# A decoder layer on one core: the first feed-forward tile dealt into the last row's second attention, the opening reordered, the end stored by token blocks

## The chip, the core and the metric

The kernel runs on one core of a Trainium2 chip. The metric is the device time of one launch in microseconds (us), the median of several runs. A difference of 0.3% is about what its measurement can tell from none.

## What is computed

One post-norm decoder layer for eight rows (b = 8) of 256 tokens with 256 features, all in float32:

```
x = layernorm(x + attn(x))          # gated slot attention, 4 heads, 64 slots, a recurrence over tokens
x = layernorm(x + xattn(x, ctx))    # retention, 16 heads of 16, rotary factors, decay mask, silu gate
x = layernorm(x + ffn(x))           # gelu(x w1 + b1) w2 + b2, hidden width 1024

q, k = swish(x Wq), swish(x Wk);  v = x Wv
f = log_sigmoid(x Wf) / 8;  s = 1 - exp(f)
hk = hk * exp(f) + k s;  p = softmax(q hk / 8);  hv = hv * exp(f) + s v;  o = p hv
attn = (o * rsqrt(mean(o^2) + 1e-5) * g_norm_w) Wo

q, k = rope(query W_Q), rope(ctx W_K);  v = ctx W_V
ret = (q k^T * decay_mask) v;  ret = (ret - mean) / sqrt(var + 1e-5)
xattn = (ret * silu(query g_w^T + g_b)) out_w^T + out_b
```

## The kernel before

TensorE multiplies in three passes: each operand is split in an upper part (`...h`, rounded, made mostly by ScalarE, L705) and a lower part (`...l`, the rest, made by VectorE, L1026, or GpSimd, L1355), and a product is upper by upper, upper by lower, lower by upper. A projection (`project`, L450) is therefore 12 matmuls of 256 columns.

The work is in **four stages that overlap by an order written out by hand**, one list for each engine: `p` (first projections of a row), `a` (first attention), `b` (second attention) and `c` (its second half). `step(p, a, b, c)` (PE L563, ACT L900, DVE L1217, POOL L1420) interleaves four rows, one in each stage; the rows are handed on by semaphores. Order of the whole: an opening with rows 0 and 1, in which the gate of all eight rows (`forget(n)`, L318, L708, L1033) is put between the operations of row 0; `step(2, 1, 0, None)`; a loop of `step(i, i-1, i-2, i-3)` for i = 3 to 7; `step(None, 7, 6, 5)`, here called the late step; `step(None, None, 7, 6)`, here called the last step; and the feed-forward over four tiles of 512 tokens (two rows each).

In the feed-forward, `ffn_up(n, f)` (L659) makes 128 of the 1024 hidden features (6 matmuls of 512 columns), ScalarE applies Gelu (L1006) and splits the upper part (L1009), VectorE the lower (L1026), and `ffn_down(n, f)` (L667) adds their share of the output (12 matmuls of 256 columns). ups run three ahead of downs. The last row's layer norm for stage b is finished inside tile 0 (L687 to L692).

What the change and the prediction touch:

- Loads all go through SP's queue in the order of L255 to L311. W2's region holds the first-stage weights, so W2 is loaded last (L307), after the loads of `xres` (L303, waits for x1 of row 6) and `cT` (L305).
- `split_ffn_weights` (L894, ACT) makes W1h and W2h in the last step; GpSimd makes W1l and W2l (L1432).
- `a_exp` (L796, ACT) feeds `a_decayed` (L1103, DVE), which feeds PE's `a_paT` (L416). PE's `b_scores` (L507) waits for `qxT` (L856).
- `b_norm`, `b_norm2` (POOL L1390, L1397) raise 16 + 16 values to the power -1/2; `a_rstd` (L1378) does it for 2 values of the first layer norm; `a_x1` (ACT L787) and PE's `b_x1T` (L481) wait for it.
- `layer_norm_stats`, `layer_norm_apply` (DVE L1060, L1069) and `ffn_rstd` (POOL L1476) end each tile; L1334 adds the residual; L310 stores 512 KB for each tile.
- The banks of PSUM: ups use 0 to 3, downs 4 and 5, the last row 6 and 7. SBUF: W1h, W2h and `hid` lie in `work_a`, `hidh`, `hidl`, `x2b` in `work_c`, x2Th, yF and xo in `work_b`, so the feed-forward can begin only when both attentions of the last row have let go of these.

```
step(None, B - 1, B - 2, B - 3)
step(None, None, B - 1, B - 2)
...
pe.wait_ge(s_wl, 2)
pe.wait_ge(s_x2T, B - 1)
ffn(0, last_row=B - 1)
with pe.Fori(1, NT) as n:
    ffn(n)
```

Of the kernel before, what the change touches and what calls it, by code (L numbers as in the profile page):

```python
# [36 lines left out]
def decoder_kernel(nc, x_tok, x_feat, c_feat, wq, wk, wv, wf, gcol, wo, rq, rk, rv, gw, gb, ow, ob,  # L37
# [21 lines left out]

    def split_weight(name, at, start=0, width=D):  # L60
        return (nc.alloc_sbuf_tensor(name + "h", [P, KK, width], F32R), over(name + "l", [P, KK, width], F32R, at, start))
# [29 lines left out]
    def split_tile(name, at=None):  # L91
        lower = over(name + "l", [P, KK, T], F32R, at) if at else nc.alloc_sbuf_tensor(name + "l", [P, KK, T], F32R)
        return nc.alloc_sbuf_tensor(name + "h", [P, KK, T], F32R), lower
# [6 lines left out]
    fh, fl = (nc.alloc_sbuf_tensor(n, [P, PACK], F32R) for n in ("fh", "fl"))  # L100
# [33 lines left out]
    SCORES = (4, 5, 6, 1)  # L134
    Sb = [work_c[:, (7 + n) * PACK:(8 + n) * PACK] for n in range(3)] + [work_b[:, 7 * PACK:8 * PACK]]
# [13 lines left out]
    W1h, W2h = over("W1h", [P, KK, F], F32R, "work_a"), over("W2h", [P, NF, D], F32R, "work_a", 4 * PACK)  # L149
    W1l, W2l = over("W1l", [P, KK, F], F32R, "W1"), over("W2l", [P, NF, D], F32R, "W2")  # L150
    x2Th, x2Tl = over("x2Th", [P, B, PACK], F32R, "work_b"), over("x2Tl", [P, B, PACK], F32R, "f_all")
    HR = 4
    hid = over("hid", [P, HR, TT], F32, "work_a", 8 * PACK)
    hidh, hidl = (over(name, [P, HR, TT], F32R, "work_c", n * HR * TT) for n, name in enumerate(("hidh", "hidl")))
    x2b = over("x2b", [P, 4, D], F32, "work_c", 8 * PACK)
    yF, xo = (over(name, [P, 4, D], F32, "work_b", (B + 2 * n) * PACK) for n, name in enumerate(("yF", "xo")))
# [7 lines left out]
    s_w_o, s_w_kv, s_w_b, s_w_f = sem("w_o"), sem("w_kv"), sem("w_b"), sem("w_f")  # L164
# [4 lines left out]
    s_half, s_wo, s_ow, s_rvm, s_rv = sem("half"), sem("wo_scaled"), sem("ow_scaled"), sem("rv_mean"), sem("rv_centred")  # L169
# [67 lines left out]

    def narrow(b, g, c, hh):
        o = g * D + (2 * c + hh) * MA
        return bank[b][:, o:o + MA]  # L240
# [11 lines left out]
    with block:  # L252
        @block.sync
        def _(sp):
# [34 lines left out]
            for w, src in ((W1, w1), (B1, b1), (B2, b2)):  # L289
                sp.dma_start(w[:], src).then_inc(s_w_f, 16)  # L290
# [16 lines left out]
            sp.dma_start(W2[:], w2).then_inc(s_w_f, 16)  # L307
            with sp.Fori(0, NT) as n:
                sp.wait_ge(s_xo, 4 * n + 4)
                sp.dma_start(out[n], xo[:]).then_inc(s_out, 16)  # L310
            sp.wait_ge(s_out, 16 * NT)  # L311

        @block.tensor
        def _(pe):
# [153 lines left out]
            def b_k(i):  # L468
# [3 lines left out]
                if isinstance(i, int) and i == 0:  # L472
                    pe.wait_ge(s_mz, B)
                    pe.wait_ge(s_az, B)
                project(bank[7], cT2, RKV2, s_bkp)

            def b_v(i):
                pe.wait_ge(s_q, rows(i + 2))
                project(bank[6], cT2, RKV2, s_bvp, 1)
# [9 lines left out]
            def b_gate(i):  # L489
                pe.wait_ge(s_vb, i + 1)  # L490
                project(bank[6], x1T, RQG2, s_bgp, 1)

            def b_kxT(i):
                transposes(bank[1], kx, s_kx, i + 1, s_kxTp)

            def b_qxT(i):
                pe.wait_ge(s_kxT, i + 1)
                transposes(bank[1], qx, s_qx, i + 1, s_qxTp)
# [8 lines left out]
            def b_scores(i, units):  # L507
# [7 lines left out]
                if n1 >= RS:  # L515
                    pe.wait_ge(s_Sb, NR * i + n1 - RS + 1)
                for g in range(KK):
                    for n in units:
                        c, r = n // 4, slice(32 * (n % 4), 32 * (n % 4) + 32)
                        last = mm(bank[SCORES[n % RS]][:, g * T:(g + 1) * T], kxT[r, g, c, :], qxP[r, g, c, :, :], start=True, stop=True)  # L520
# [38 lines left out]
            def b_x2T(i, b=3):  # L559
                pe.wait_ge(s_PT, 2 * rows(i + 3))  # L560
                transposes(bank[b], x2.ap().rearrange("p c d -> p (c d)"), s_x2, NC * (i + 1), s_x2Tp)

            def step(p, a, b, c):  # L563
                late = a is None
# [26 lines left out]
                if c is not None:  # L591
                    b_project(c)
                if b is not None:
# [4 lines left out]
                if p is not None:  # L598
# [19 lines left out]
                if a is not None:  # L618
                    b_k(a)
                    a_project(a)  # L620
# [16 lines left out]
            a_paT(0)  # L637
            forget(5)
# [6 lines left out]
            forget(7)  # L645
            a_onT(0)
            a_decay(1)
            b_k(0)
# [5 lines left out]
            step(None, None, B - 1, B - 2)  # L654


            xh, xl = (x.rearrange("p (n r) x -> p n r x", r=2) for x in (x2Th, x2Tl))

            def ffn_up(n, f):  # L659
                passes = [(w, x, kk) for kk in range(KK) for w, x in ((W1h, xh), (W1h, xl), (W1l, xh))]  # L660
                for m, (w, x, kk) in enumerate(passes):
                    last = mm(bank[f % HR].rearrange("p (r t) -> p r t", r=2), w[:, kk, f * P:(f + 1) * P],  # L662
                              x[:, n, :, kk * T:(kk + 1) * T],
                              start=m == 0, stop=m == len(passes) - 1)
                last.then_inc(s_hp, 1)

# [903 lines left out]
```

## Time and profile before

| | |
|---|---|
| median of 3 runs | 429.68 us (429.64 to 430.94) |
| the profiled execution | 429.53 us, of which the span of instructions is 427.7 |
| busy in the span | PE 384.9 (90%), PE weight loads 345.0, DVE 280.6, ACT 223.2, POOL 185.2 |
| mean granted TensorE clock | 0.963 of full |
| the chain that ended last | PE 75%, POOL 7%, DVE 6%, issue 6%, ACT 5% |
| TensorE clock in 40 slices | `9689999999999999999999999998696999999997` |
| TensorE busy in 40 slices | `8599798999999999999999999975769999999991` |

Engines: PE is TensorE, PEld its weight loads, DVE VectorE, ACT ScalarE, POOL GpSimd, SP the queue that issues the loads and stores. A digit of the last two rows is a slice of 10.7 us in tenths; the clock row is in tenths of full speed (its two levels are 1.2 and 2.4 GHz, so 5 is a slice at the lower one). A busy PE at the lower clock takes twice as long for the same work, so the two rows are read together. "issue" is time in which an engine waited for nothing that the profile shows.

### The profile page before, as it was taken

The page shows a single profiled execution, that of the slowest core. Times are in us where ns is not written, and L with a number is a line of the kernel's source. Part 1 is how long each engine was busy: PE and PEld are TensorE (multiplying, and loading weights), DVE is VectorE, ACT ScalarE, POOL GpSimd, SP SyncE. Part 2 cuts the span into 40 slices and gives each one's busy share as a digit, 9 for nine tenths or more (in the row PEclk, how much of TensorE's full clock was granted, in tenths as well). Part 3 has the DMA queues.
Part 4 walks back from the last instruction along what each step waited for, and adds up shares of the span by engine and source line. Part 5 has one row for each costly group of instructions (what it writes and reads, how often), then busy time and mean ns, then how long its engine had stood idle before and what let it go on. Part 6 is the DMA issues. An engine that isn't in the chain of part 4 may idle for free.

```text
span 427.7 us, 9121 instructions
## 1 busy us (share of the span) xinstructions
PE 384.9 (90%) x3416; PEld 345.0 (81%) x3416; DVE 280.6 (66%) x512; ACT 223.2 (52%) x397; POOL 185.2 (43%) x196
## 2 busy tenths in 40 slices
PE   8599798999999999999999999975769999999991
PEld 7588697898888888889888889865647988989891
DVE  3457588579777958868867967865574735373724
ACT  5669647656346454554554644631646638273630
POOL 1012333275555557358358557245866423040401
PEclk9689999999999999999999999998696999999997
DMA  7158210011001001001011000400000001001011
GB/s 228 54 177 273 94 46 5 4 30 44 2 25 49 0 25 49 0 25 49 0 25 51 0 0 1 149 2 0 0 2 2 0 2 50 2 0 49 0 49 50
DMA packets 8887, 17.21 MB, mean 40 GB/s; under 512 B 1313, under 2 KB 3233, under 8 KB 8481
## 3 DMA queue, kind: packets, MB, share of 16 engines
q1 hardware_dynamic: 8864, 16.92, 12.0%
q8 instruction: 14, 0.23, 0.2%
q14 instruction: 9, 0.07, 0.1%
HBM read 14.82 MB, written 2.10 MB: 40 GB/s over the span
## 4 chain that ended last, share of the span: by engine, by line
PE 75%; POOL 7%; DVE 6%; issue 6%; ACT 5%; POOLq 0%; DVEq 0%; ACTq 0%
PE bank L453 17%; PE bank L662 11%; PE bank L673 11%; PE bank L394 6%; PE bank L520 4%; PE bank L537 4%; POOL rr L1398 4%; PE bank L325 4%; PE bank L351 4%; PE bank L444 2%; PE bank L427 2%; PE bank L447 2%; PE bank L445 2%; DVE work_c L1163 1%; POOL rsA L1351 1%
## 5 line engine op out<-in xcount | busy, mean ns | idle before, releaser
L1026 DVE TENSOR_TENSOR hidl<-hid,hidh 128x512 fp32r<-128x512 f32 x32 | 26.0, 827 | 29.7 <-ACT hidh L1009 15.0
L1006 ACT ACTIVATE hid<-bank,B 128x512 f32<-128x512 f32 x32 | 22.0, 689 | 33.4 <-PE bank L662 33.1
L1163 DVE TENSOR_TENSOR work_c<-bank,Mask 128x512 f32<-128x512 f32 x48 | 30.2, 685 | 10.1 <-PE bank L520 9.9
L673 PE MATMUL bank<-W2h,hidh 128*128 128x256 f32 x128 | 36.1, 282 | 0.0
L673 PE MATMUL bank<-W2h,hidl 128*128 128x256 f32 x128 | 35.9, 280 | 0.0
L673 PE MATMUL bank<-W2l,hidh 128*128 128x256 f32 x128 | 35.9, 280 | 0.0
L785 ACT ACTIVATE x<-x1b,nmB,rsB 128x256 f32<-128x256 f32 x16 | 8.7, 593 | 40.8 <-POOL nmB L1376 40.8
L1355 POOL TENSOR_TENSOR cTl<-cT,cTh 128x512 fp32r<-128x512 f32 x8 | 10.2, 1279 | 45.6 <-ACT cTh L705 45.6
L662 PE MATMUL bank<-x2Th,W1h 128*128 (+1 forms) x64 | 26.3, 411 | 0.0
L662 PE MATMUL bank<-x2Tl,W1h 128*128 (+1 forms) x64 | 25.9, 405 | 0.0
L662 PE MATMUL bank<-x2Th,W1l 128*128 (+1 forms) x64 | 25.9, 405 | 0.0
L673 PEld LDWEIGHTS bank<-W2h,hidh 128*128 128x128 f32 x128 | 24.0, 188 | 0.9
L673 PEld LDWEIGHTS bank<-W2l,hidh 128*128 128x128 f32 x128 | 24.0, 188 | 0.9
L673 PEld LDWEIGHTS bank<-W2h,hidl 128*128 128x128 f32 x128 | 24.5, 192 | 0.0
L1473 POOL TENSOR_TENSOR x2b<-e_all,B 128x512 f32<-128x512 f32 x8 | 10.6, 1347 | 30.9 <-DVE yF L1334 30.9
L1395 POOL TENSOR_TENSOR rr<-rr,Half 128x16 f32<-128x16 f32 x8 | 23.7, 2959 | 0.6
L1355 POOL TENSOR_TENSOR xTpl<-xTp,xTph 128x512 fp32r<-128x512 f32 x7 | 12.0, 1719 | 26.0 <-ACT xTph L705 26.0
L1398 POOL TENSOR_TENSOR rr<-rr,Half 128x16 f32<-128x16 f32 x8 | 23.2, 2902 | 0.0
L453 PE MATMUL bank<-RQGh,x1Th 128*128 128x256 f32 x64 | 20.1, 313 | 2.4 <-DVE x1Tl L1026 2.4
L394 PE MATMUL bank<-Ident,work_a 128*128 128x128 f32 x96 | 15.2, 281 | 7.3 <-issue 5.3
L520 PE MATMUL bank<-work_c 32*128 32x256 f32 x256 | 18.3, 399 | 2.8 <-ACT qxT L856 2.2
L1009 ACT ACTIVATE hidh<-hid 128x512 fp32r<-128x512 f32 x32 | 20.2, 632 | 1.0
(230 smaller groups left out, 1381.3 us busy)
## 6 DMA issues: line engine op xcount, KB each, us to landing
work_c<-in_x_feat SPq DMA_DIRECT2D x8, 256.0 KB, 2.8
cT<-in_c_feat SPq DMA_DIRECT2D x8, 256.0 KB, 2.9
xres<-in_x_tok SPq DMA_DIRECT2D x8, 256.0 KB, 2.6
W<-in_w SPq DMA_DIRECT2D x2, 1024.0 KB, 7.3
out_rows<-xo SPq DMA_DIRECT2D x4, 512.0 KB, 2.6
xTp<-in_x_feat SPq DMA_DIRECT2D x7, 256.0 KB, 2.6
work_b<-in_rope SPq DMA_DIRECT2D x1, 1024.0 KB, 5.3
W<-in_wf SPq DMA_DIRECT2D x1, 256.0 KB, 2.7
```

The costliest lines, as they stand in the source:

```text
L394: last = tr(dst[:, o:o + P], src[:, i:i + P], Ident[:])
L453: last = mm(dst[:, c * D:(c + 1) * D], x_part[:, kk, c * P:(c + 1) * P], w_part[:, kk, n * D:(n + 1) * D], start=m == 0, stop=m == 3 * KK - 1)
L520: last = mm(bank[SCORES[n % RS]][:, g * T:(g + 1) * T], kxT[r, g, c, :], qxP[r, g, c, :, :], start=True, stop=True)
L662: last = mm(bank[f % HR].rearrange("p (r t) -> p r t", r=2), w[:, kk, f * P:(f + 1) * P], x[:, n, :, kk * T:(kk + 1) * T], start=m == 0, s ...
L673: last = mm(bank[4 + t // 2][:, (t % 2) * D:(t % 2 + 1) * D], h[:, f % HR, t * P:(t + 1) * P], w[:, f, :], start=f == 0 and t % 2 == 0 and ...
L1006: activation(hid[:, f % HR, :], bank[f % HR][:], ACT.Gelu, bias=B1[:, f:f + 1]).then_inc(s_h, 1)
L1009: activation(hidh[:, f % HR, :], hid[:, f % HR, :], ACT.Copy).then_inc(s_hh, 1)
L1026: v.tensor_tensor(dst, src, upper.bitcast(F32), ALU.subtract).then_inc(done, 1)
L1163: v.tensor_tensor(quarters(Sb[n % RS], 4), quarters(bank[SCORES[n % RS]][:], 4), causal_four, ALU.mult).then_inc(s_Sb, 1)
L1355: g.tensor_tensor(dst[:], src[:], upper[:].bitcast(F32), ALU.subtract).then_inc(done, 1)
L1395: g.tensor_tensor(rr[:, 0:HB], rr[:, 0:HB], Half[:, 0:HB], ALU.pow).then_inc(s_rr, 1)
L1398: g.tensor_tensor(rr[:, HB:], rr[:, HB:], Half[:, HB:], ALU.pow).then_inc(s_rr, 1)
```

## The change

It has five parts.

1. **Opening.** VectorE splits Wv's lower part before it waits for ScalarE's gate of row 0. On every engine the gates `forget(1)` to `forget(7)` move to other places between the operations of rows 0 and 1, and `b_k(0)` moves ahead of `a_onT(0)`. In `step(2, 1, 0, None)` PE runs `p_v(2)` where other steps have `b_project`. W1 is split in that step (ACT and POOL).
2. **Late step.** ACT waits for W2 and splits W2h after `b_kxT`, before `a_exp`; then it loads Gelu's table. POOL splits W2l after `cTl`. `b_v(7)` and `b_k(7)` move up, and `ffn_up(0, 0)` goes before `a_project(7)`. DVE runs `rope_k(7)` before `b_norm(6)`.
3. **Last step and tile 0.** They become one list: each engine's operations of tile 0 are dealt between those of row 7.
4. **Room.** W1h, W2h, hid, hidh, hidl, x2b, yF, xo and the first two x2Th get other places; hidl lies over hid, so Gelu now waits for the down product of four before. Ups of tile 0 use banks 0 and 1, later ones 0, 1, 4, 5; downs use 2 and 3, the last tile's 2, 3, 6, 7. Row 7's second half moves into tile 1. The tiles are written out, not looped.
5. **End.** In the last tile the downs of f = 5, 6, 7 are done block by block of 128 tokens, each block is normalized as it ends, and it is stored by itself (four stores of 128 KB for one of 512 KB).

The core of the diff, with its changes of tile places and semaphore names left out:

```diff
@@ SP
-            sp.dma_start(W2[:], w2).then_inc(s_w_f, 16)
-            with sp.Fori(0, NT) as n:
+            sp.dma_start(W2[:], w2).then_inc(s_w_down, 16)
+            with sp.Fori(0, NT - 1) as n:
                 sp.wait_ge(s_xo, 4 * n + 4)
                 sp.dma_start(out[n], xo[:]).then_inc(s_out, 16)
-            sp.wait_ge(s_out, 16 * NT)
+            for t in range(4):
+                sp.wait_ge(s_xo, 4 * (NT - 1) + t + 1)
+                sp.dma_start(out[NT - 1][:, t:t + 1, :], xo[:, t:t + 1, :]).then_inc(s_out, 16)
@@ PE, step
                 if c is not None:
                     b_project(c)
+                elif p is not None:
+                    p_v(p)
...
+                if late:
+                    b_v(a)
...
-                    b_retT(b, 7 if late else 4)
+                    b_retT(b, 4)
+                if late:
+                    b_k(a)
                 if a is not None:
                     a_onT(a)
...
-                if a is not None:
+                if late:
+                    ffn_up(0, 0)
+                elif a is not None:
                     b_k(a)
-                    a_project(a)
+                a_project(a)
@@ PE, opening
             p_v(0)
+            forget(1)
             pe.wait_ge(s_dw, 1)
             a_decay(0)
-            forget(1)
+            forget(2)
             a_scores(0)
             a_kbT(0)
-            forget(2)
+            forget(3)
             a_logits(0, 0)
             a_logits(0, 1)
-            forget(3)
             forget(4)
+            forget(5)
             a_state(0)
             a_paT(0)
-            forget(5)
             a_weights(0)
             forget(6)
             p_v(1)
             a_out(0)
             p_qk(1, 6, Wq2, s_qp)
             p_qk(1, 5, Wk2, s_kp)
-            forget(7)
+            b_k(0)
             a_onT(0)
             a_decay(1)
-            b_k(0)
+            forget(7)
             a_project(0)
@@ PE, row 7 and tile 0
+            ffn_up(0, 1)
+            ffn_up(0, 2)
+            b_kxT(i, 6)
+            b_x1T(i)
+            ffn_down(0, 0)
+            ffn_up(0, 3)
+            b_q(i)
+            b_gate(i)
+            b_rgT(i - 1)
+            b_state(i)
+            ffn_down(0, 1)
+            b_qxT(i, 5)
+            ffn_up(0, 4)
+            b_project(i - 1, 4)
+            ffn_down(0, 2)
+            b_scores(i, LAST_UNITS[0], LAST_SCORES)
+            b_carried(i)
+            ffn_up(0, 5)
+            b_sum(i, LAST_UNITS[0])
+            b_scores(i, LAST_UNITS[1], LAST_SCORES)
+            ffn_down(0, 3)
+            ffn_up(0, 6)
+            b_sum(i, LAST_UNITS[1])
+            b_scores(i, LAST_UNITS[2], LAST_SCORES)
+            ffn_down(0, 4)
+            ffn_up(0, 7)
+            b_sum(i, LAST_UNITS[2])
+            ffn_down(0, 5)
+            b_retT(i, 7)
+            b_x2T(i - 1, 4)
+            ffn_down(0, 6)
+            ffn_down(0, 7)
...
+            for t in range(4):
+                ffn_down_end(NT - 1, t)
@@ ACT
+            def split_down_weights():
+                act.wait_ge(s_w_down, 16)
+                act.wait_ge(s_k, B)
+                for n in range(2):
+                    split_upper(W2h[n][:], W2[:, 4 * n:4 * n + 4, :], s_wh)
+
+            def gelu_table():
+                activation(Sink[:], One[:], ACT.Gelu)
@@ ACT, step (late = p is None)
                     b_kxT(b)
-                if ffn_weights:
-                    split_ffn_weights()
+                if late:
+                    split_down_weights()
                 if a is not None:
                     a_exp(a)
+                if late:
+                    gelu_table()
@@ ACT, opening: forget(7) moves to just before split_weights2
...
@@ ACT, row 7 and tile 0
+            def hidden(n, f):
+                act.wait_ge(s_hp, NF * n + f + 1)
+                after(act, s_hused, NF * n + f + 1 - HR)
+                activation(hid[:, f % HR, :], bank[up_bank(n, f)][:], ACT.Gelu, bias=B1[:, f:f + 1]).then_inc(s_h, 1)
+                act.wait_ge(s_h, NF * n + f + 1)
+                activation(hidh[:, f % HR, :], hid[:, f % HR, :], ACT.Copy).then_inc(s_hh, 1)
+
+            hidden(0, 0)
+            a_x1(i)
+            b_x1T(i)
+            hidden(0, 1)
+            hidden(0, 2)
+            b_kxT(i, 6)
+            b_rgT(i - 1)
+            hidden(0, 3)
+            b_qxT(i, 5)
+            b_gate(i)
+            hidden(0, 4)
+            split_x2(1)
+            hidden(0, 5)
+            b_x2(i - 1)
+            hidden(0, 6)
+            hidden(0, 7)
+            b_retT(i)
+            b_x2T(i - 1, 4)
+            b_square(i, 7)
@@ DVE, opening
             v.tensor_copy(Wv2[0][:], Wv).then_inc(s_pwh, 1)
+            split_lower(Wv2[1][:], Wv, Wv2[0][:], s_pwh, 3, s_pwl)
             dve.wait_ge(s_ln, 1)
...
             split_lower(fl[:], f_all[:, 0, :], fh[:], s_fh, 1, s_fl)
-            split_lower(Wv2[1][:], Wv, Wv2[0][:], s_pwh, 3, s_pwl)
...
-            forget(7)
             a_keys(1)
             a_keys_next(1)
+            forget(7)
             split_weights2()
@@ DVE, late step
                     split_bank(onT, 3, s_onTh, a, s_onT)
+                if late:
+                    rope_k(a)
                 if b is not None:
                     b_norm(b)
@@ DVE, end: last_sum(t) adds, takes the statistics; last_apply(t - 1) follows it
+            last_sum(0)
+            for t in range(1, 4):
+                last_sum(t)
+                last_apply(t - 1)
+            last_apply(3)
@@ POOL, step
-                if ffn_weights:
-                    split_lower(W1l, W1, W1h, s_wh, 1, s_wl)
-                    split_lower(W2l, W2, W2h, s_wh, 2, s_wl)
...
                     split_lower(cT2[1], cT, cT2[0], s_cTh, a + 1, s_cTl)
+                if late:
+                    pool.wait_ge(s_wh, 3)
+                    for n in range(2):
+                        last = g.tensor_tensor(W2l[:, 4 * n:4 * n + 4, :], W2[:, 4 * n:4 * n + 4, :], W2h[n][:].bitcast(F32), ALU.subtract)
+                    last.then_inc(s_wl, 1)
                 if p is not None:
                     f_split(p)
+                if second:
+                    split_lower(W1l, W1, W1h, s_wh, 1, s_wl)
                 if c is not None:
                     b_rstd(c)
@@ POOL, row 7: a_rstd(7), then b_norm2(6), b_gated(6)
```

## Rows read from the trace of the kernel before

**Rows 1.** Stretches: bounds, length, busy PE, PEld, DVE, ACT, POOL (counts), clock, DMA, GB/s.

```profile
10.50:56.30 45.80, 37.94 (x246) 33.34 (x246) 25.96 (x39) 31.49 (x54) 7.74 (x8) 0.89 0.43 141
...
261.10:286.90 25.80, 23.53 (x273) 21.06 (x272) 21.68 (x40) 11.81 (x24) 12.31 (x16) 1.00 0.19 62
286.90:323.90 37.00, 24.02 (x209) 20.92 (x210) 21.41 (x35) 13.77 (x22) 23.53 (x19) 0.82 0.00 0
323.90:351.00 27.10, 26.62 (x166) 23.87 (x165) 13.31 (x21) 15.18 (x23) 12.59 (x11) 0.93 0.01 2
351.00:418.40 67.40, 67.35 (x433) 60.73 (x431) 32.84 (x74) 34.30 (x53) 13.60 (x12) 1.00 0.06 24
418.40:427.70 9.30, 0.00 (x0) 0.00 (x0) 4.60 (x16) 0.00 (x0) 1.21 (x2) 0.76 0.14 57
```

**Rows 2.** The chain that ended last, 8 to 25 us: start, length, what.

```profile
13.65 0.61 DVE Wvl L1026
...
14.30 2.94 PE bank L453 x12
...
17.27 0.61 ACT vs L742
...
20.06 3.43 PE bank L325 x8
```

**Rows 3.** The same chain, 25 to 92 us.

```profile
56.33 0.65 PE bank L375 x8
...
61.58 0.66 PE bank L394 x4
...
73.42 1.63 PE bank L453 x12
75.05 1.01 PE bank L537 x32
```

**Rows 4.** The one line that loads W2: its issue, and the time to landing.

```profile
L307 SPq DMA_DIRECT2D W<-in_w x1: 430/430/430, 267.2 to 267.2; - x1
...
DMA to landing us min/median/max: 8.0/8.0/8.0
```

**Rows 5.** Instructions in order of time, late step, ACT: start, length, line, operands, idle before.

```profile
270.84 0.63 ACT L799 ACTIVATE work_a<-work_a 128x512 f32<-128x512 f32 x1 [1.42 <-DVE work_a L1101]
```

**Rows 6.** The chain again, from 255 us to the second tile.

```profile
275.83 1.15 PE bank L520 x16
...
290.66 4.17 PE bank L453 x24
...
296.97 0.71 POOL rsA L1351
...
298.63 2.87 POOL rr L1398
...
340.06 1.41 PE bank L673 x12
341.47 1.40 PE bank L662 x6
...
344.28 1.41 PE bank L453 x12
```

**Rows 7.** In order of time, last step: POOL splits W1l while DVE sums two halves.

```profile
304.44 4.57 POOL L1355 TENSOR_TENSOR W1l<-W,W1h 128x2048 fp32r<-128x2048 f32 x1 [0.87 <-ACT W1h L705]
...
307.16 2.41 DVE L1144 TENSOR_TENSOR work_c<-work_c 128x512 f32<-128x512 f32 x1
```

**Rows 8.** In order of time, ACT in the step of row 2.

```profile
81.72 1.28 ACT L747 ACT_TABLE_LOAD   x1
```

**Rows 9.** The chain, after the last matmul.

```profile
418.49 1.42 DVE yF L1334 x4
...
422.08 1.05 POOLq L252
...
423.90 0.65 DVE xo L1072 x2
```

More of the change, by code:

```diff
@@ new lines, in ffn_down_part, with ffn_down @@
+            def ffn_down_part(n, f, t):
+                whole = n < NT - 1
+                for m, (h, w) in enumerate(((hidh, W2h[f // 4][:, f % 4, :]), (hidh, W2l[:, f, :]), (hidl, W2h[f // 4][:, f % 4, :]))):
+                    last = mm(down_out(n, t), h[:, f % HR, t * P:(t + 1) * P], w,
+                              start=f == 0 and m == 0 and (t % 2 == 0 or not whole), stop=f == NF - 1 and m == 2, skip_group_check=True)
+                return last
+            def ffn_down(n, f):
+                pe.wait_ge(s_hl, NF * n + f + 1)
+                if n == 0 and f == 0:
+                    pe.wait_ge(s_on, B)
+                    pe.wait_ge(s_onT, B)
+                if n > 0 and f == 0:
+                    pe.wait_ge(s_yF, 4 * n)
+                if n == NT - 1 and f == 0:
+                    pe.wait_ge(s_x2T, B)
+                    pe.wait_ge(s_yB, B)
+                for t in range(4):
+                    last = ffn_down_part(n, f, t)
+                last.then_inc(s_hused, 1)
@@ L563, in step, with ffn_down_end @@
+            def ffn_down_end(n, t):
+                for f in range(NF - TAIL, NF):
+                    if t == 0:
+                        pe.wait_ge(s_hl, NF * n + f + 1)
+                    last = ffn_down_part(n, f, t)
+                last.then_inc(s_hused, 1)
             def step(p, a, b, c):
-                late = a is None
+                late = p is None
                 if a is not None:
@@ L653, in _ @@
             step(None, B - 1, B - 2, B - 3)
[L654 to L665, printed above, removed]
@@ L667, in ffn_down @@
-            def ffn_down(n, f):
-                pe.wait_ge(s_hl, NF * n + f + 1)
-                if f == 0:
-                    after(pe, s_yF, 4 * n)
-                for t in range(4):
-                    for m, (h, w) in enumerate(((hidh, W2h), (hidh, W2l), (hidl, W2h))):
-                        last = mm(bank[4 + t // 2][:, (t % 2) * D:(t % 2 + 1) * D], h[:, f % HR, t * P:(t + 1) * P], w[:, f, :],
-                                  start=f == 0 and t % 2 == 0 and m == 0, stop=f == NF - 1 and m == 2, skip_group_check=True)
-                last.then_inc(s_hused, 1)
@@ L694, in _ @@
-            pe.wait_ge(s_wl, 2)
-            pe.wait_ge(s_x2T, B - 1)
-            ffn(0, last_row=B - 1)
-            with pe.Fori(1, NT) as n:
-                ffn(n)
+                    if n == 1 and f == 1:
+                        b_rgT(i, 6)
+                    if n == 1 and f == 3:
+                        b_project(i, 6)
+                    if n == 1 and f == 7:
+                        b_x2T(i, 7)
+            for t in range(4):
+                ffn_down_end(NT - 1, t)
         @block.scalar
```

380 lines of the change are left out of this document (239 added, 141 removed).

## The prediction

> **What bounds the kernel now.** I read the stretches first [rows 1]. From 351.0 to 418.4, three tiles of the feed-forward, PE is busy 67.35 of 67.4 us at full clock: nothing there can give time but less work, and the change takes none away. From 286.9 to 323.9, the last step, it is busy 24.0 of 37.0 at a mean clock of 0.82. That clock means 0.36 of the stretch at the lower level (13.3 us), so even the busy time is partly work at half speed. The opening, 10.5 to 56.3, has 7.9 idle and clock 0.89; the end has 9.3 with no PE at all. Then the chain, stretch by stretch: what stands between PE's pieces is a sequence of small waits over ACT, DVE and POOL. So the gain to be had is idle PE time and half-speed time in three places, and the question for each is which wait still ends last once PE has other work.
>
> **The opening.** Wv's lower part is made at 13.65, after the gate of row 0; `p_v(0)` starts at 14.30, at the lower clock, 2.94 for 12 matmuls [rows 2] that take 1.41 at the full one [rows 6]. Put first, the split lets `p_v(0)` follow directly at 10.5; `forget(1)` (1.9 at full clock, 3.43 here [rows 2]) follows to 13.8. PE then waits for `vs`, which came at 17.27 [rows 2] and now comes some 1.6 earlier (the q half of row 0 no longer stands behind the split): idle 1.9 instead of 3.8, and I take the clock to stay up. From 10.5 to the first step, PE's work is 33.7 at full speed (my list of its operations), against 45.8 passed [rows 1]: 12.1 of idle and slow time. With the gates one place forward I find idle of 1.9 + 0.9 + 0.9 and some tenths, so the step starts at 48.2 where it started at 56.33 [rows 3]. It doesn't keep all of this: DVE's residual of row 0 now stands behind `forget(7)` and the splits of RQG and OW, which wait for ACT's, to 51.1. The transpose of x1, at 61.58 [rows 3], comes at 55.6. **Term: -6.0**, between -3 (the clock falls after all) and -9 (of 12.1, with DVE's detour hidden). The loads that the gates release start earlier by as much and land ahead of use. W1's split, new in this step, takes 1.95 of ACT in a gap of 3, and 4.6 of POOL [rows 7] ending about when `a_norm(1)` is due: 0, at worst +1.
>
> **The step of row 2.** `p_v(2)`, 1.6 us long, ahead of a sum that starts at 75.05 [rows 3], moves into a wait of 2.3 before the scores; the masks that the sum needs were done 0.9 sooner (DVE, in order of time). **Term: -0.9**, between 0 and -1.6.
>
> **The late step, where time is lost.** W2 is issued at 267.2 and lands 8.0 later [rows 4], at 275.2. It can't be issued sooner: in SP's queue it is behind two loads, one of which waits for x1 of row 6. ACT now waits for it ahead of `a_exp`, done at 270.84 before [rows 5]. With W2h (2.0) the exp starts at 277.2, 6.4 late. Queued behind it on ACT: DVE's decayed weights, hence PE's `a_paT`; Gelu's table (1.28, by [rows 8]); the split of rg and the copies of qx. PE has nothing to do from 273.2 to 278.6, and then works for some 4 us at half clock. Scores start at 283.1, not 275.83 [rows 6]: +7.3. POOL's W2l comes behind `cTl`, from 286.0 for 4.6 (W1l's size [rows 7]), so layer norm of row 5 waits for it: +1.7. It is partly repaid, for `b_v(7)` and `b_k(7)` fill the wait for `on`. The projection of row 7 ends at 302.0 rather than 294.8 (24 matmuls in 4.17 [rows 6]), with 2.8 of new work done (`b_v(7)`, one up of 1.40).
>
> That POOL's split can hold up DVE shows in [rows 7]: a sum of two SBUF halves took 2.41, where its neighbours take 0.69, and ended when W1l did. The Trainium skill says so too (SBUF — State Buffer, Who interferes with whom): a VectorE instruction with two SBUF inputs is blocked by a GpSimd one that reads SBUF. By that rule the masks (one input in PSUM) run on beside W2l and only the gate's product waits, which changes no term.
>
> **Row 7 and tile 0.** After 302.0 PE does two ups and a transpose, to 305.3. x1 of row 7 is behind DVE's `rope_k(7)` and `b_norm(6)` (2.7 together) and behind POOL's power, 2.87, and its own, 0.71 [rows 6]; ACT's x1 is ready at 309.2. So PE idles another 4.0 and the clock falls. From there PE's list is 8 downs of 1.41, 5 ups of 1.40, 3 projections of 1.41 [rows 6], scores and sums of 8 units (2.2 each, from 1.15 and 1.01 for four [rows 3, 6]), transposes and state 3.1: 30.0. ACT has 20 in these 30 and DVE 22, and I find no wait above 0.3, if the power of row 6 comes ahead of use as it does here. With +2.3 for one low-clock stretch and +0.9 of small waits, tile 1 starts at 342.5 instead of 351.0 [rows 1]. It then carries what tile 0 did for the last row: a projection of 1.41 [rows 6] and two transposes, 2.3. **Term: 351.0 - 342.5 - 2.3 = -6.2**. Bounds: -14 if the 7.3 of the late step were hidden; 0 if every handover costs 0.25 over the 25 of the list. I take my walk through the queues, as its pieces are rows at their own sizes. Tiles 1 to 3 cost nothing: downs still follow ups by three, and the new wait of Gelu for the down of four before is for one already issued. The new order of banks and tiles changes no size.
>
> **The end.** Adds 1.42 for four blocks, statistics 1.9, the power of four values 1.05, then four products, then the store [rows 9]: 9.3 after PE [rows 1]. By blocks PE ends at 418.6 (+0.2: hidl of f = 7 is wanted 1.4 sooner). One block is 1.06 of PE but about 1.55 of DVE (0.4 add, 0.4 statistics, 0.2, 0.4 product and gaps), so DVE runs behind: block 3's sum ends at 420.7, its power (0.5, an estimate from 0.71 for two values and 1.05 for four [rows 6, 9]) at 421.9, the product at 422.4, not 424.5. Four issues of 0.43 [rows 4] run between. **Term: -2.1**, between -1.2 and -3.2.
>
> **Sum.** -6.0 - 0.9 - 6.2 - 2.1 = -15.2, from the profiled execution's 429.53 (0.15 under the median): 414.3.
>
> **Rivals.**
> - *The lists repay all of it.* If ACT's wait for W2 is hidden, or the opening keeps its eight, the loss of 7 is gone: about 406. For it: 7.9 + 13.0 + 9.3 of idle PE [rows 1]. Against it: the 8.0 of the load. 0.12.
> - *The function tables switch.* Tanh is used twice after Gelu's table is loaded. A load costs 1.28 [rows 8]; four more come if one table doesn't hold both, 5.1 of ACT. One lies ahead of `cTl` and W2l, on the path (1.3); one in ACT's wait for x1 (0); two in a stage with 10 spare, about 1: 416.6. No row shows the two functions under one table. 0.12. The Trainium skill (ScalarE: Activation LUTs, Table sets: the hidden batching unit) lists tanh beside exp and gelu as a set's anchor by itself, and gives 2.7 a switch; by that the price is 10.8, while PE's 0.64 before [rows 8]'s load shows no such extra.
> - *The dealt-in list gives nothing.* Handovers on two banks of ups, and POOL's additions of x2b against DVE's two-input splits, eat the 6.2: 420.5. For it: in [rows 1] the last step needed 37 for 24 busy. 0.12.
> - *Slower: the clock stays down.* Place: the 30.0 of PE work from 309 on. It was at half clock for 13.3 of 37 where waits recurred [rows 1]. If the dealt-in list leaves PE so broken that it stays down throughout, +30 less the 2.3: 442. The whole is slower from 15 more us of lost time, that is from half of this list at the lower level beyond my 2.3. PE has work at each of its waits, which speaks against. 0.04.
>
> **How the numbers follow.** The forecast has 0.60: 414.3. The range, 406 to 421, takes in the first three rivals and the bounds of the opening (-3) and of row 7 (0) one at a time; it leaves out the clock, and both bounds at once. All cases but the last are faster by over 0.3%, what a measurement can tell: 0.95, same 0.01, slower 0.04.
>
> **What would show it.** Right: `p_v(0)` near 10.5 at full clock; the first step at about 48; a wait of ACT of 5 to 6 before W2h in the late step, `a_paT` some 6 late, the clock at its lower level then; x1 of row 7 some 7 after its projection; PE nearly unbroken from there; tiles at 22.4; the last product 4 after PE. Wrong: no wait for W2 (another wait ordered ACT before), table loads after Gelu's first, or PE waits over 1 us in the dealt-in list.

## The result, and the profile after

The changed kernel takes 415.95 us (median of 4, 415.04 to 416.24) where the kernel before took 429.66 (median of 4, 428.65 to 430.94): ratio 0.9676, 95% interval 0.9646 to 0.9706. I forecast 414.3 in a range of 406 to 421. The profiled execution took 416.24 with a span of 414.3, so 13.3 less than that of before; my sum said 15.2.

The stretches of the changed kernel, bounds as they answer to [rows 1] (same columns): the opening, the step of row 2, the late step until x1 of row 7, tile 0 with row 7, tiles 1 to 3, and what follows PE's last matmul.

```profile
9.50:46.44 36.94, 34.29 (x255) 31.11 (x253) 24.36 (x37) 30.22 (x53) 7.38 (x8) 1.00 0.55 176
46.44:81.50 35.06, 30.88 (x308) 28.45 (x308) 24.12 (x40) 23.48 (x37) 15.19 (x14) 0.90 0.08 24
255.80:303.30 47.50, 36.62 (x340) 31.99 (x339) 29.79 (x54) 20.43 (x39) 24.98 (x27) 0.91 0.10 34
303.30:338.60 35.30, 35.30 (x287) 31.09 (x288) 18.93 (x32) 16.25 (x28) 10.40 (x12) 0.92 0.01 2
338.60:408.80 70.20, 70.16 (x452) 63.31 (x451) 43.55 (x92) 35.89 (x56) 23.85 (x24) 1.00 0.06 23
408.80:414.30 5.50, 0.00 (x0) 0.00 (x0) 2.31 (x8) 0.00 (x0) 1.71 (x5) 0.71 0.28 95
```

Three things are to be seen. The opening runs at full clock in 36.9 us where it had 45.8. From x1 of row 7 on PE is never idle. And the end without PE is 5.5, not 9.3. What is left is between 46 and 81 and between 256 and 303: idle, and a clock of 0.9.

DVE's residual of attention 1 runs once a row and is a good milestone: before, it starts at 56.42 (row 0), 89.58 (row 1) and 261.21 (row 6), now at 49.04, 84.13 and 255.85. Up to row 6 the change brings 5.36; from there to PE's last matmul 152.95 where it took 157.16, so 4.21; behind PE 3.8. Together 13.4.

The chain of the changed kernel in the step of row 2 (start, length, what):

```profile
46.44 0.65 PE bank L393 x8
...
50.03 2.10 issue
52.12 0.41 PE bank L426 x2
...
53.54 0.43 PE bank L427 x2
53.97 0.43 PE bank L429 x2
54.39 0.85 PE bank L412 x4
```

The step starts at 46.44 (56.33 in [rows 3]); then PE waits 2.1 for the masks of row 1, the clock falls to its lower level, and a pair of small matmuls takes 0.43 where it takes 0.22 at the full one. The granted clock is 0.50 from 53 to 59.5 and 1.00 from 60 on.

The late step: first ACT in order of time, then the chain.

```profile
268.96 2.00 ACT L805 ACTIVATE W2h<-W 128x1024 fp32r<-128x1024 f32 x2 [4.90 <-DMA W<-in_w]
270.87 0.61 ACT L899 ACTIVATE work_a<-work_a 128x512 f32<-128x512 f32 x1
271.50 1.28 ACT L1013 ACT_TABLE_LOAD   x1
...
275.84 0.65 ACT L943 ACTIVATE gt<-gz 128x512 f32<-128x512 f32 x1
...
316.25 0.64 ACT L943 ACTIVATE gt<-gz 128x512 f32<-128x512 f32 x1
```

```profile
267.80 4.51 issue
272.30 1.94 PE bank L412 x8
...
274.26 2.93 PE bank L471 x12
277.19 1.53 PE bank L549 x16
...
303.28 1.12 PE bank L412 x4
```

ACT stands 4.90 for the load of W2; the exp behind it starts at 270.87, where by the shift of 5.36 it would have been 265.5 [rows 5]. PE idles 4.51 and works at half clock until 278; the scores start at 277.19 (270.5 by [rows 6] and the shift).

The end: DVE, last products and block, in order of time.

```profile
409.41 0.41 DVE L1515 TENSOR_TENSOR yF<-x2b,bank 128x256 f32<-128x256 f32 x1
...
411.51 0.41 DVE L1524 TENSOR_SCALAR xo<-yF,mvF,rsF 128x256 f32<-128x256 f32 x1 [0.71 <-POOL rsF L1542]
```

The last product ends 3.1 after PE, where four sums, statistics and one power had it at 6.2 [rows 9].

### The profile page after: what moved, and what is told of

It is laid out like the page before. It is cut to its first block, busy times and chain, and to the rows that moved or that the text cites. A ratio compares the mean times of both kernels' runs of the same rounds, so it can differ in the third digit from the quotient of the medians.

```text
span 414.3 us, 8962 instructions
## 1 busy us (share of the span) xinstructions
PE 383.1 (92%) x3416; PEld 344.2 (83%) x3416; DVE 282.1 (68%) x512; ACT 222.5 (54%) x399; POOL 187.8 (45%) x203
## 4 chain that ended last, share of the span: by engine, by line
PE 74%; POOL 8%; issue 7%; DVE 6%; ACT 5%; POOLq 0%; DVEq 0%; ACTq 0%
PE bank L471 17%; PE bank L625 11%; PE bank L618 10%; PE bank L412 6%; PE bank L369 4%; PE bank L549 4%; PE bank L566 4%; POOL rr L1589 3%; PE bank L343 2%; PE bank L462 2%; PE bank L445 2%; PE bank L465 2%; PE bank L463 2%; POOL W1l L1546 1%; POOL rsA L1542 1%
## 5 line engine op out<-in xcount | busy, mean ns | idle before, releaser
L625 PE MATMUL bank<-W2h,hidh 128*128 128x256 f32 x128 | 37.2, 291 | 0.0
L1161 DVE TENSOR_TENSOR hidl<-hid,hidh 128x512 fp32r<-128x512 f32 x32 | 23.0, 732 | 17.1 <-ACT hidh L1121 17.1
L618 PE MATMUL bank<-x2Th,W1h 128*128 128x512 f32 x64 | 26.1, 408 | 0.0
L618 PE MATMUL bank<-x2Tl,W1h 128*128 128x512 f32 x64 | 25.6, 401 | 0.0
L618 PE MATMUL bank<-x2Th,W1l 128*128 128x512 f32 x64 | 25.5, 398 | 0.0
L1584 POOL TENSOR_TENSOR rr<-rvar,EpsB 128x32 f32<-128x32 f32 x8 | 4.2, 524 | 37.2 <-DVE rvar L1303 37.2
L549 PE MATMUL bank<-work_c 32*128 32x256 f32 x256 | 19.9, 406 | 1.2 <-ACT qxT L956 0.8
L412 PEld LDWEIGHTS bank<-Ident,work_a 128*128 128x128 f32 x96 | 10.7, 144 | 12.0 <-issue 10.7
```

The costliest lines, as they stand in the source:

```text
L412: last = tr(dst[:, o:o + P], src[:, i:i + P], Ident[:])
L549: last = mm(bank[banks[n % len(banks)]][:, g * T:(g + 1) * T], kxT[r, g, c, :], qxP[r, g, c, :, :], start=True, stop=True)
L618: last = mm(bank[up_bank(n, f)].rearrange("p (r t) -> p r t", r=2), w[:, kk, f * P:(f + 1) * P], x[:, :, kk * T:(kk + 1) * T], start=m == ...
L625: last = mm(down_out(n, t), h[:, f % HR, t * P:(t + 1) * P], w, start=f == 0 and m == 0 and (t % 2 == 0 or not whole), stop=f == NF - 1 an ...
L1161: v.tensor_tensor(dst, src, upper.bitcast(F32), ALU.subtract).then_inc(done, 1)
```

## The experiments

A caution on all of them: executions of one and the same kernel differed by more here than I had assumed (the kernel before, run beside each group: 427.24 to 432.25, 424.13 to 429.82, 426.44 to 432.07). So each time stands beside a length read in the trace of one execution, from one residual to another.

### One part undone: the opening, the end

The first (x1_old_opening) has PE's, ACT's and DVE's old order up to the step of row 2:

```diff
 # ACT (PE and DVE likewise)
             forget(1)
             a_next(0)
+            p_split(1)
+            a_kbT(0)
             forget(2)
-            a_kbT(0)
-            p_split(1)
-            forget(3)
...
 # DVE
-            split_lower(Wv2[1][:], Wv, Wv2[0][:], s_pwh, 3, s_pwl)
...
             split_lower(fl[:], f_all[:, 0, :], fh[:], s_fh, 1, s_fl)
+            split_lower(Wv2[1][:], Wv, Wv2[0][:], s_pwh, 3, s_pwl)
```

> The changed kernel with only its opening put back (order of the eight gates, of Wv's lower split and of row 0's and row 1's pieces on PE, ACT and DVE). In the trace of the changed kernel the first step starts at 46.4 where it started at 56.3, and the step after the first at 110.0 where it was 115.5. My theory: the opening is worth the 5.4 that arrive at step 3, so 416.0 becomes 421.4, ratio 0.981 to the kernel before, step 3 at 115.4. Rival: part of the opening's 9.9 is taken back in the next step by a wait of W1's split for data or by the clock, a wait that is not there when the step starts later; then undoing costs 7 to 9, 423 to 425. Second rival: half of the gain is from the moved p_v of row 2, then undoing costs 3 to 4, 419.5.

419.7 us (418.26 to 420.47), ratio 0.977 (0.970 to 0.984). Row 6's residual starts at 259.26, 3.4 later than in the changed kernel; I had said 5.4, and the rival with 3 to 4 is nearest in size. Its reason isn't: the moved `p_v`, with W1's split beside it, is 0.9 only, since from row 0's to row 1's residual this kernel takes 32.25 at full clock, the kernel before 33.16. What is missing is that the new opening, in the changed kernel's execution, is followed by the fall of the clock: 35.09 for the same stretch. Behind the old opening PE waits 0.37 for the masks of row 1 (at 58.12), behind the new one 2.10. The old order doesn't bring back all of the 9.9 either: the first step starts at 54.57 here, at 56.33 in the kernel before, and where these 1.8 come from is open.

The second (x2_old_end) has the old end (one sum, one power, one store for the last tile):

```diff
-            for t in range(4):
-                ffn_down_end(NT - 1, t)
 # DVE
-            last_sum(0)
-            for t in range(1, 4):
-                last_sum(t)
-                last_apply(t - 1)
-            last_apply(3)
+            layer_norm_stats(NT - 1, yF, bnF, mvF, s_yF, s_bnF, s_mvF, 4, counts=4)
+            layer_norm_apply(NT - 1, yF, mvF, rsF, s_rsF, 4, xo, s_xo)
```

> The changed kernel with only its end put back: the last tile's downs in the old order, one sum, statistics, power of four values, four products, one store. In the trace of the changed kernel the span ends 5.5 after PE's last matmul where it was 9.3, and the last tile takes 22.85 where it took 22.4. My theory: the end is worth 3.8 - 0.4 = 3.4, so 419.4, ratio 0.976. Rival, my prediction's 2.1: some of the 3.8 is from somewhere else (the order of the tail around it); then 418.1, ratio 0.973. Where in the end it is gained: PE's end to the last product 3.1 here, 6.2 in the old form by theory.

420.05 us (417.02 to 420.76), ratio 0.978 (0.971 to 0.985). From the last tile's first Gelu to the end of the span it takes 30.44 (384.76 to 415.2), the changed kernel 26.91 (387.39 to 414.3): the end is worth 3.5, as the first theory had it. What follows PE's last matmul in this kernel:

```profile
405.90:415.20 9.30, 0.00 (x0) 0.00 (x0) 4.56 (x16) 0.00 (x0) 1.22 (x2) 0.61 0.14 57
```

### W1's split (x4_w1_lower_later)

```diff
 # POOL, step of row 2
-                if second:
-                    split_lower(W1l, W1, W1h, s_wh, 1, s_wl)
                 if c is not None:
                     b_rstd(c)
...
                 if b is not None:
                     b_norm(b)
+                if second:
+                    split_lower(W1l, W1, W1h, s_wh, 1, s_wl)
```

> The changed kernel with POOL's lower split of W1 (4.55) moved behind POOL's last instruction of the step of row 2. It stands on the chain now: ACT's upper split ends 69.9, POOL's lower 74.6, x1b 1.7 at 1.20 beside it, the variance's power after it. My theory: step 3 starts 2 earlier: 414.0, ratio 0.963. Rival: PE at its lower clock until 61 and the queue of PE set the step's end, POOL's split is only alongside: then 0 to 0.5, 415.5 to 416.

Both theories fell: 420.94 us (419.66 to 423.47), slower than the changed kernel. Rows 0 to 1 take 32.04; with the split in its place and the clock up (in the trace of x3_w2_upper_later, the next experiment) 32.27. So W1's split, though it stands on the chain with 4.55, costs 0.2 there, if so little can be read from single executions. At the step's end it costs far more: rows 1 to 2 take 40.85 instead of 34.57. POOL, in order of time, in this experiment:

```profile
82.89 4.55 POOL L1546 TENSOR_TENSOR W1l<-W,W1h 128x2048 fp32r<-128x2048 f32 x1
87.39 0.65 POOL L1540 TENSOR_TENSOR rsA<-mvA,Eps 128x2 f32<-128x2 f32 x1
```

Row 1's variance waits until 87.39, though its residual started at 81.12: x1, and PE with it, stand behind the split (PE is busy 0.85 of the 5 us from 85 on), and PE's small matmuls of 90 to 95 are at the lower clock (0.50 there). Row 6's residual starts 3.4 later than in the changed kernel and not 6.3, for in this execution the clock had stayed up at 52.

### W2's splits, one after the other

The wait that I had forecast as the loss. First (x3_w2_upper_later) ACT's part moves behind the gate's tanh:

```diff
 # ACT, late step
-                if late:
-                    split_down_weights()
                 if a is not None:
                     a_exp(a)
...
                 if late:
+                    split_down_weights()
                     split_x2(0)
```

> The changed kernel with ACT's split of W2 (and so its wait for the load) moved from ahead of the softmax's exp to behind the gate's tanh in the late step; POOL's lower split stays behind cT's. My theory: exp is done some 5 earlier, PE's idle 4.5 at 267.8 and the low clock after it go, scores 6 earlier; cT's and W2's splits come 2 to 3 earlier; of this 4 arrive at the end: 412.0, ratio 0.959. Rival: x1 of row 7 is set by POOL (W2l 4.7, two powers 2.9 each), whose chain hardly moves; then under 1.5 arrives: 414.5 to 416, ratio 0.965 to 0.968.

412.85 us (411.22 to 413.73), ratio 0.961 (0.953 to 0.968). The residual of row 5 in attention 2 starts 14.74 after row 6's residual, before 14.37, in the changed kernel 21.38: locally 6.6, as forecast. But at the end of the span only 2.5 is left (155.96 against 158.45 from row 6's residual), between the 4 of the theory and the 1.5 of the rival. The place where it stays, POOL in order of time and then the chain:

```profile
273.61 1.28 POOL L1545 TENSOR_TENSOR cTl<-cT,cTh 128x512 fp32r<-128x512 f32 x1 [10.46 <-ACT cTh L805]
274.85 4.66 POOL L1629 TENSOR_TENSOR W2l<-W,W2h 128x1024 fp32r<-128x1024 f32 x2
```

```profile
278.37 4.37 issue
282.74 1.08 PE bank L412 x4
```

PE waits 4.37 for x2 of row 5, whose variance stands behind W2l. So next (x5_w2_both_later) POOL's part moves as well, behind the norm of attention 1:

```diff
 # POOL, late step (ACT as in x3_w2_upper_later)
-                if late:
-                    pool.wait_ge(s_wh, 3)
...
                     a_decayed(a)
                     a_norm(a)
+                if late:
+                    pool.wait_ge(s_wh, 3)
+                    for n in range(2):
+                        last = g.tensor_tensor(W2l[:, 4 * n:4 * n + 4, :], W2[:, 4 * n:4 * n + 4, :], W2h[n][:].bitcast(F32), ALU.subtract)
+                    last.then_inc(s_wl, 1)
```

> As x3_w2_upper_later, and POOL's lower split of W2 moved too, from behind cT's lower part to behind the norm of attention 1 (ahead of the power of attention 2). In x3 the scores of row 6 start 6.6 earlier in their step but x1 of row 7 only 1.5 and tile 1 2.5, since PE waits 4.37 at 278.4 for x2 of row 5, whose variance stands behind W2l (4.66) on POOL. Theory: this wait goes, 4 more are had until the residual of row 7, and 3 of them reach tile 1; time from the late step's start to the end of the span 152 to 153 (158.45 in the changed kernel, 155.96 in x3): some 410 where x3 has 412.85. Rival: then POOL's W2l stands ahead of the power of row 6, and x1 of row 7 waits for that: 0 to 1 gained, 412 to 413.

409.78 us (408.77 to 410.83), ratio 0.958 (0.949 to 0.966), and 151.83 from row 6's residual to the end: another 4.1, by the theory (152 to 153 were expected). In the same group of runs the changed kernel had 415.61. Then the chain of this one shows the wait that is late next:

```profile
285.91 4.63 POOL W2l L1640 x2
290.54 0.04 issue
290.59 2.38 PE bank L618 x6
```

PE's first up waits for W2l, which it doesn't read; its one semaphore counts both weights. Two tries on top of this one, DVE's order and then that wait:

```diff
 # DVE, late step (x6_w2_and_rope)
+                if b is not None:
+                    b_norm(b)
                 if late:
                     rope_k(a)
-                if b is not None:
-                    b_norm(b)
```

> As x5_w2_both_later, and DVE's reduction for the norm of row 6 ahead of its rope of row 7's keys (two products and a sum, 2.0 together) in the late step. POOL's power of row 6 (2.9), and x1's own power behind it, start at that reduction. Theory: x1 of row 7 comes 1.9 earlier and 1 to 1.5 of it arrive: 408.5 to 409. Rival: POOL isn't free earlier (W2l stands there now), or the residual's statistics on DVE come later by the rope: 0, same as x5.

410.43 us (409.22 to 410.68), 152.7 from row 6's residual: nothing gained, the rival. POOL wasn't free.

```diff
 # PE (x9_up_waits_w1_only)
 ffn_up(0, 0):
-                    pe.wait_ge(s_wl, 2)
+                    pe.wait_ge(s_wl, 1)
 ffn_down(0, 0):
+                    pe.wait_ge(s_wl, 2)
```

> As x5_w2_both_later, and PE's first up of the feed-forward waits only for W1's lower part; the first down waits for W2's. In x5 PE stands idle from 286.4 to 290.6, until W2l (4.66 on POOL) is done, though the up reads no W2; behind the up stands the projection of row 7. Theory: the up starts 3.5 to 4 earlier, the projection too; x1 of row 7 then waits for POOL's power of row 6, behind W2l, so 2 to 2.5 arrive: 149.5 from the late step's start to the span's end (x5: 151.8), 407.5. Rival: POOL sets x1 alone (power 2.9 and its own after W2l): under 1, 409.

408.6 us (407.54 to 410.05), ratio 0.952 (0.947 to 0.957), but 151.74 from row 6's residual where 149.5 was expected. In size that is the rival, in its reason not. The projection of row 7 came earlier (its residual 34.6 after row 6's, not 38.2), and x1 of row 7 did too: PE transposes it 40.7 after row 6's residual, in x5_w2_both_later 43.1, the 2.4 of the theory. But PE, done sooner, now waits 4.1 for it, and the clock falls behind this wait. The wait (line, for whom, total, times, longest), POOL in order of time, and the stretch from the transpose of x1 of row 7 to the end of the span, x5_w2_both_later and then this one (columns of [rows 1]):

```profile
PE bank L412 <- ACT x L886: 4.1, 1, 4.1
```

```profile
284.57 4.72 POOL L1641 TENSOR_TENSOR W2l<-W,W2h 128x1024 fp32r<-128x1024 f32 x2
290.51 0.24 POOL L1584 TENSOR_TENSOR rr<-rvar,EpsB 128x32 f32<-128x32 f32 x1 [1.22 <-DVE rvar L1303]
290.83 2.90 POOL L1586 TENSOR_TENSOR rr<-rr,Half 128x16 f32<-128x16 f32 x1
```

```profile
300.20:408.90 108.70, 103.17 (x738) 92.30 (x738) 65.59 (x131) 52.15 (x84) 35.99 (x39) 0.99 0.05 20
296.46:407.50 111.04, 105.51 (x738) 94.47 (x738) 64.83 (x131) 52.09 (x84) 35.93 (x39) 0.96 0.05 20
```

PE is idle as long in both and busy 2.3 longer in the second, at a clock of 0.50 from 296.4 to 300: what x1 gained, the fall took. In x5_w2_both_later the clock fell too, from 291 to 295, but ahead of a wait of 1.8 for x1, which took up the delay. POOL's power of row 6 waits 1.22 for DVE's reduction here, so W2l wasn't the last thing it waited for.

The next takes W2l off POOL altogether and starts row 6's power sooner:

```diff
 # DVE, late step, behind split_x2(0) (x10_w2_lower_on_dve; POOL's is gone, b_norm ahead of rope_k)
+                    dve.wait_ge(s_wh, 3)
+                    for n in range(2):
+                        last = v.tensor_tensor(W2l[:, 4 * n:4 * n + 4, :], W2[:, 4 * n:4 * n + 4, :], W2h[n][:].bitcast(F32), ALU.subtract)
+                    last.then_inc(s_wl, 1)
```

> As x9_up_waits_w1_only, with W2's lower split made by DVE (two differences of 128 by 1024, 1.2 each by RQG's) behind the split of x2, where DVE waits 2.2 for the norm's power, and the reduction for row 6's norm ahead of row 7's rope. Theory: POOL's power of row 6 starts 2 earlier than in x9 and nothing of W2 is left on the chain: x1 of row 7 another 1 to 2 earlier, 148 from the late step's start, 406. Rival: the normalised output of row 7 comes later on DVE, or the power wasn't last: same as x9.

149.99 from row 6's residual, 1.75 less than in x9_up_waits_w1_only: the size expected for this step, though 148 isn't reached, but not by the path expected. x1 of row 7 comes no earlier; PE transposes it 41.3 after row 6's residual, 40.7 in x9_up_waits_w1_only. DVE's split of W2 (2.36 from 282.08 on) stands beside POOL's power of 8 values for the output of row 7, which takes 2.51 here and 1.65 elsewhere, and row 7's residual starts 36.4 after row 6's, not 34.6: the rival's reason. What is gained lies behind x1: PE waits 1.8 for it, not 4.1, the clock is up, and the stretch from there to the end takes 108.67, not 111.04. That the size came out is luck. The time, 409.76, says nothing beside it: two executions at 407 (the profiled one among them) and two at 412.5.

### The masks of row 1, the clock, and all together

```diff
 # DVE, step of row 2 (x7_masks_first)
-            split_weights2()
             dve.wait_ge(s_e, B)
-            step(2, 1, 0, None)
+            step(2, 1, 0, None, second=True)
...
                     a_residual(b)
                     a_mask(a)
+                if second:
+                    split_weights2()
```

> The changed kernel with DVE's splits of RQG and OW (1.9) moved behind the residual of row 0 and the masks of row 1. They stand ahead of both, the residual starts 2.5 after its projection, and PE waits 2.1 for the masks at 50.0. Theory: the wait falls under 0.7, x1 of row 0 comes 1.5 to 2 earlier, the clock doesn't fall there: from the residual's old place to row 1's residual 2 less than 32.2 where the clock stays up, 414 or less, ratio 0.963. Rival: RQG's lower part, wanted by the projection of row 0's queries, then comes last, or the opening's gain is given back by POOL: under 0.5, 416.

413.95 us (412.80 to 415.04) beside 415.61 for the changed kernel; row 1's residual at 82.40, against 83.12 in an execution whose clock went the same way. So 0.7 of the 2 expected. The chain shows the other 1.3: PE now waits 1.2 for x1, and in x1's chain on POOL stands

```profile
50.59 0.71 POOL rsA L1543
51.31 0.07 issue
51.37 1.22 POOL nmA L1566
...
52.67 0.54 POOL nmA L1568
```

These two tiny products take 0.20 each elsewhere. They now run beside DVE's splits of RQG (51.33 to 52.55) and of OW (52.46 to 53.14), which have two SBUF inputs each, and end as these do.

The changed kernel was run once more beside it (x8_changed_again).

> The changed kernel itself, unchanged. Two kernels with the same code up to the late step had the step of row 2 in 32.2 where it took 35.1 in the profiled execution of the changed one, and lost 1.8 earlier instead. Theory: this is from one execution to the next (the clock falls once, at 15 or at 52, by how long PE waits at 10 for vs and at 50 for the masks), so this run shows either form, the sum up to row 1's residual within 83 to 84.1. Rival: both have something of their own; then this one has the clock down at 52 again and 84.1.

The execution profiled here was the slowest of its five (421.05; the others 413.57 to 416.41), with the clock down at both places and row 1's residual at 88.14: outside the range that I gave, so "falls once" was wrong. That the form isn't the kernel's shows in the other traces too, whose code is the same up to there: row 1's residual starts at 83.0 and 83.1 where the clock fell at 15 (x2, x3), at 83.9 to 85.5 where it fell at 52 (the changed kernel, x5, x6, x9, x10), at 88.1 where it fell at both, and at 81.1 where it didn't fall (x4, without W1's split there; some 81.3 with it). One fall costs 1.7 to 4 us here, both 6.8.

The last kernel (x11_all_together) is x10_w2_lower_on_dve with this edit of x7_masks_first added.

> As x10_w2_lower_on_dve, and the masks of row 1 ahead of the splits of RQG and OW (x7_masks_first, worth 0.7 against an execution with the same clock up to there, up to 2.9 where the clock else falls at 52). Theory: 1.5 less than x10: some 404.5, ratio 0.943 to the kernel before. Rival: what x7 gained was the clock's own luck: same as x10.

403.95 us (6 runs, 403.39 to 406.73), ratio 0.9437 (0.9393 to 0.9482), beside 429.16 for the kernel before: faster than both kernels, and by 12 than the changed one. From row 6's residual to the end 149.4. Its profiled execution took 403.39. The page's row of granted clock, in 40 slices of the span, changed kernel and this one:

```profile
PEclk9999969999999999999999999969969999999998
```

```profile
PEclk9999999999999999999999999999999999999999
```

All three dips are gone, but the waits ahead of them are only in part. PE still waits 1.2 for x1 of row 0, 2.7 at 280.8 and 2.4 for x1 of row 7. The wait of 2.7 is the same in x10_w2_lower_on_dve, by the same code, and there the clock fell behind it. x10_w2_lower_on_dve and then this kernel (chain, and columns of [rows 1]):

```profile
284.06 2.72 issue
...
287.00:291.00 4.00, 4.00 (x19) 3.55 (x18) 2.89 (x5) 1.91 (x3) 1.49 (x2) 0.61 0.00 0
```

```profile
280.80 2.73 issue
...
276.00:294.00 18.00, 12.84 (x112) 10.88 (x111) 10.86 (x18) 6.45 (x13) 13.53 (x13) 1.00 0.00 1
```

The span is 12.7 shorter than that of the changed kernel's profiled execution. Up to row 6's residual it is 3.65: about 2.8 the fall at 52 that didn't come, and 0.8 the masks. From there to x1 of row 7 it is 6.7, and behind it 2.3, again a fall that didn't come. So about 5 of the 12.7 is clock, and how much of it an execution gets isn't decided by the edits alone.

## Why the prediction was right, and where it missed

**Total and sign** held: 415.95 in 406 to 421, 1.65 above the forecast. Step by step it is two shortfalls (1.45 up to row 1's residual, 1.8 from row 6's to PE's end) and one surplus (1.5 at the end), which partly cancel; that the sum lies as near as 1.65 is in part luck, and so is which form of the clock the execution took.

**The opening.** The first step starts 9.9 earlier, forecast 8.1, and the transpose of x1 7.2 earlier (54.39 against 61.58 in [rows 3]), forecast 6.0. "I take the clock to stay up" held for the opening in this execution; a bound of -3 if not was the right kind of caution.

**The step of row 2** is the step that failed: forecast -0.9, measured +1.7 (-7.2 at x1 of row 0, -5.45 at row 1's residual). The moved `p_v`, with W1's split, gives its 0.9 (x1). The term that I put at nothing is the clock at this place: PE waits 2.1 for row 1's masks behind the splits of RQG and OW, of which I had reckoned only what x1 loses, and half-speed work follows. That is 35.09 where traces with the clock up have 32.25 (x1) and 32.27 (x3), so 2.8. With no fall at all (x4) row 1's residual comes 8.3 earlier than before, more than the 6.9 that I had summed up to there; with the one at 52 it is 5.45. W1's split, for which I had 0 and at worst +1, costs 0.2 (x4), although it fills 4.55 of the chain.

**The late step** went nearly as written: ACT waits 4.9 (forecast 5 to 6), the exp is 5.4 late (6.4; the 270.84 that I called its end is its start, which changes nothing, as both are starts), the scores 6.7 (7.3), the residual of row 7 starts at 302.5 on the old axis (projection done 302.0), x1 of row 7 is there at 308.6 (309.2). The load landed in 7.1, not 8.0. That W2 is the cause was shown by x3 and x5: moving both parts gives back 6.6, of which 4.3 up to x1 of row 7 and 2.3 behind it, where the clock doesn't fall (108.70 for 111.02).

**Row 7 and tile 0**: -6.0 forecast up to PE's end (with the +0.2 of the last tile), -4.2 measured. From x1 of row 7 PE is busy 35.30 of 35.30, with a clock of 0.92; I had 30.0 of work, 2.3 for the clock and 0.9 of waits, 33.2. The term that was mis-sized is the 30.0, my list of operations. The same list in x5_w2_both_later, at full clock and without a wait:

```profile
300.20:333.20 33.00, 33.00 (x287) 28.97 (x288) 19.72 (x32) 16.26 (x28) 10.41 (x12) 1.00 0.01 2
```

So 2.3 of the 35.3 is the clock, as forecast, and 33.0 is work. By that trace's chain the scores and sums took 6.2 (three pieces of 1.07 and three of 1.00) where I had 4.4, the 8 downs 12.0 where I had 11.3, and transposes and state 3.5 where I had 3.1; ups and projections came out at their sizes.

**The end**: -2.1 forecast (-2.3 behind PE's end), -3.8 measured behind PE, 3.5 net (x2). DVE's block is 1.30 to 1.36 and not 1.55, which brings the last product to 3.1 after PE instead of 3.8; and I had no term for the store: last product to span's end is 2.4 where it was 3.2, its landing 1.9 for 128 KB instead of 2.6 for 512 KB.

**The rivals.** Function tables: ACT loads one table at 271.50 and none ahead of either tanh (275.84, 316.25), so Gelu and tanh share it. The load stands between exp, which ends at 271.48, and an activation at 272.79: nothing but its 1.28 is lost. The Trainium skill (ScalarE: Activation LUTs, Table sets: the hidden batching unit) lists gelu as an anchor by itself; here the trace differs, and decides. "The dealt-in list gives nothing" and "the clock stays down" are refuted by the stretch 303.3 to 338.6. "The lists repay all of it" was wrong for the change but right as a price: with W2's waits out of the way the kernels take 404 to 410.

That POOL's W2l doesn't hold up DVE's masks, which read PSUM, shows in order of time, POOL and then DVE beside it:

```profile
279.35 4.68 POOL L1630 TENSOR_TENSOR W2l<-W,W2h 128x1024 fp32r<-128x1024 f32 x2
```

```profile
280.50 0.68 DVE L1298 TENSOR_TENSOR work_b<-bank,Mask 128x512 f32<-128x512 f32 x1
281.10 1.28 DVE L1249 TENSOR_TENSOR work_a<-bank,Mask 128x512 f32<-128x512 f32 x2
```

They keep their 0.68, as the Trainium skill has it (SBUF — State Buffer, Who interferes with whom).

## What to carry to other kernels

A load that comes late is waited for by one instruction, but paid for by everything queued behind it on every engine that touches it: W2 had to be taken out of two queues (ACT, POOL) before the 6.6 came back, and each step showed the next wait. Length on the chain isn't cost: 4.55 of W1l there was worth 0.2, while the same split at the step's end put 6.3 between the residuals of rows 1 and 2. A fall of the clock is a cost of its own, apart from the wait before it: here 2.8 behind a wait of 2.1 in one execution and nothing behind the same wait in another, and nothing either where PE had to wait again soon after. So ask of each wait what PE does behind it, and hold two executions against each other only with their rows of granted clock side by side.

## What I had not expected of the hardware

- After waits of the same length, at the same place in the same code, the clock fell in one execution and not in another. The chain of x3_w2_upper_later, to be held against that of the changed kernel above:

```profile
51.83 2.11 issue
53.94 0.41 PE bank L426 x2
...
55.02 0.22 PE bank L427 x2
```

And that of x4_w1_lower_later, whose code is the same up to there:

```profile
50.08 2.10 issue
...
53.25 0.22 PE bank L427 x2
```

Idle 2.11 and 2.10 and then 0.22 for the pair in these two, idle 2.10 and then 0.43 in the changed kernel. The first of the two had been at the lower level from 15 on for some 3 us, the second not at all before, so an earlier fall isn't what keeps the clock up. What decides it is open.

- The hold between POOL and DVE goes both ways: POOL's products of 128 by 2 values took 1.22 and 0.54 instead of 0.20 beside DVE's two-input splits of 128 by 1024 and 128 by 512 (x7, and again in x11), and its power of 128 by 8 took 2.51 instead of 1.65 beside DVE's of 128 by 1024 (x10), as DVE's sum took 2.41 instead of 0.69 beside POOL's [rows 7].
